# Two wide attention stages of a decoder kernel, looped one batch at a time, written out as one stage

### What does this kernel compute?

```python
# self attention, rotary factors t on q and k (rotate_every_two folded into the weights by the kernel)
q = hidden_states @ Wq.T + bq;  k = hidden_states @ Wk.T + bk;  v = hidden_states @ Wv.T + bv
q = q * t + rotate_every_two(q) * t
k = k * t + rotate_every_two(k) * t
scores = jnp.einsum('bsh,bth->bst', q, k) / math.sqrt(128)
out = jnp.einsum('bst,bth->bsh', softmax(scores), v)
# x = layernorm(x + out)

# cross attention over ctx, masked
q = x @ Wq.T + bq;  k = ctx @ Wk.T + bk;  v = ctx @ Wv.T + bv
scores = jnp.einsum('bqd,bkd->bqk', q, k) / jnp.sqrt(256)
scores = jnp.where(attention_mask == 0, NEG, scores) + causal
out = jnp.einsum('bqk,bkd->bqd', softmax(scores), v)
# x = layernorm(x + out)

# then: a mixture of 8 experts, two attentions with 16 heads, and 6 layers of windowed attention and MLP
```

### What was edited?

The two looped stages become one stage, `stage_wide`, for 8 bodies (4 self, 4 cross) written out in the program without a loop. In each body the transposes and projections of the next body stand between the steps of the present one, the last tile's `pt` and `pv` move into the next body, and its normalization after that body's second step. qT, kT and v get two buffers; the copy of x and the separate buffers for x plus bias and for the sum go away, as these are now made in place in x. SyncE's first block issues only the identity and the first batch of x; the rest is issued in the stage's own block. The diff, cut to its core:

```diff
-def stage_wide_attention(nc, shared, stage, w, rope, cross):
+def stage_wide(nc, shared, w_self, w_cross, rope, load_later):
...
+        srcT = sb("srcT", [P, KC, S])
+        qT = sb("qT", [P, 2, KC, S])
+        kT = sb("kT", [P, 2, KC, S])
+        v = sb("v", [P, 2, TB, D])
...
-        steps = [("xin",), ("xt",), ("q",), ("k",), ("v",)]
-        for t in range(TB):
-            steps.append(("s", t))
-            if t >= 1:
-                steps.append(("pt", t - 1))
-            if t >= 1:
-                steps.append(("pv", t - 1))
-        steps += [("pt", TB - 1), ("pv", TB - 1), ("ln",)]
-        banks = {"xt": (0, 1), "q": (2, 3), "k": (0, 1), "v": (2, 3)}
+        def body():
+
+            early = {0: [("xt", 1, 0), ("xt", 1, 1)], 1: [("q", 1, 1)], 2: [("k", 1, 1)], 3: [("v", 1, 1)]}
+            late = {0: [("q", 1, 0)], 1: [("k", 1, 0)], 2: [("v", 1, 0)], 3: []}
+            for n in range(TB):
+                off = -1 if n == 0 else 0
+                yield from [("s", 0, n), ("max", 0, n), ("pt", off, n - 1), ("e", 0, n), *early[n],
+                            ("pv", off, n - 1), *late[n]]
+                if n == 1:
+                    yield from [("ln", -1), ("bias", 1)]
+                if n == 2:
+                    yield ("norm", -1)
+                if n == 3:
+                    yield ("mask", 1)
+
+        full = list(body())
+        banks, ring = {}, 0
+        for step in full:
             kind = step[0]
-            if kind in banks:
-                for i in range(2):
-                    ps.fill(step + (i,), banks[kind][i])
+            if kind in ("xt", "pt"):
+                banks[step] = 2 + ring % 2
+                ring += 1
             elif kind == "s":
-                ps.fill(step, 4 + step[1] % 2)
-            elif kind == "pt":
-                ps.fill(step, 0 + step[1] % 2)
+                banks[step] = 4 + step[2] % 2
             elif kind == "pv":
-                ps.fill(step, 6 + step[1] % 2)
-
-        ps.finish(shared, NB)
+                banks[step] = 6 + step[2] % 2
+            elif kind in ("q", "k", "v"):
+                banks[step] = step[2]
+
...
+        phases, ps = [], None
+        for it in range(-1, BODIES + 1):
+            ps = Psum(shared, it, ps, True)
+            steps = [step for step in full if present(step, it)]
+            for key, bank in banks.items():
+                if present(key, it):
+                    ps.fill(key, bank)
+            ps.finish(shared, 1)
+            phases.append((steps, ps, it))
+
...
-            with sp.Fori(0, NB) as it:
-
-                key = ("s", 2)
-                sp.wait_ge(ps.sem_filled(key), ps.last_time(key, it))
-                sp.dma_start(srcT[:], w["ctxT"][it].rearrange("(c p) s -> p c s", p=P)).then_inc(src_ready, 16)
-                sp.dma_start(mask_int[:], w["mask"][it].partition_broadcast(P)).then_inc(mask_landed, 16)
+            def load_source(b):
+                sp.dma_start(srcT[:], w_cross["ctxT"][b].rearrange("(c p) s -> p c s", p=P)).then_inc(src_ready, 16)
+                sp.dma_start(mask_int[:], w_cross["mask"][b].partition_broadcast(P)).then_inc(mask_landed, 16)
+
+            load_later(sp, load_source)
+            for b in range(1, NB):
+                _, ps, it = phases[NB + b - 1]
+                wait_filled(sp, ps, ("v", 1, 1), it)
+                sp.wait_ge(keep_ready, b)
+                load_source(b)
 
...
+            for steps, ps, it in phases:
...
+                        c = step[2]
+                        if c == 0:
+                            if cross(j):
+                                pe.wait_ge(x_ready, j - NB + 1)
+                            elif j == 0:
+                                pe.wait_ge(shared["x_first"], 32)
+                            elif j == 1:
+                                pe.wait_ge(shared["x_rest"], 16)
+                        empty(step, it)
+                        for t in range(TB):
+                            mm = nc.tensor.transpose(ps.ap(step)[:, t * P:(t + 1) * P],
+                                                     x_all[:, tile(j, t), c * P:(c + 1) * P], ident[:])
+                        mm.then_inc(ps.sem_filled(step), 1)
...
+                            if j == 0:
+                                pe.wait_ge(weights_ready, 1)
+                            elif j == NB:
+                                pe.wait_ge(w["landed"], w["loads"])
+                            for c in range(KC):
+                                wait_drained(pe, ps, ("xt", off, c), it)
...
-                    if kind == "xin":
-
-                        key = ("pv", 0)
-                        act.wait_ge(ps.sem_drained(key), ps.last_time(key, it))
-                        nc.scalar.copy(xin[:], x_all[:, bass.ds(it * TB, TB), :]).then_inc(xin_ready, 1)
...
+            def load_later(sp, load_source):
+                for st in ORDER:
+                    for of, dst, src in loads:
+                        if of == st:
+                            sp.dma_start(dst, src).then_inc(landed[st], 16)
+                    if st == "a0":
+                        sp.dma_start(x_all[:, S // P:, :], x_tiles[:, S // P:, :]).then_inc(landed["x_rest"], 16)
+                    elif st == "x0":
+                        load_source(0)
+
             with nc.Block() as block:
                 @block.sync
                 def _(sp):
                     sp.dma_start(ident[:], ins["ident"]).then_inc(landed["x"], 16)
-                    sp.dma_start(x_all[:], ins["x"].rearrange("b (t p) d -> p (b t) d", p=P)
-                                 ).then_inc(landed["x"], 16)
-                    for st, dst, src in sorted(loads, key=lambda load: ORDER.index(load[0])):
-                        sp.dma_start(dst, src).then_inc(landed[st], 16)
-                    sp.wait_ge(landed["x"], 32)
+                    sp.dma_start(x_all[:, 0:S // P, :], x_tiles[:, 0:S // P, :]).then_inc(landed["x"], 16)
...
-            stage_wide_attention(nc, shared, "a0", a0, rope, cross=False)
-            stage_wide_attention(nc, shared, "x0", x0, None, cross=True)
+            stage_wide(nc, shared, a0, x0, rope, load_later)
```

More of the change, by code:

```diff
@@ L920, in stage_wide_attention @@
         rs_ready = sem("rs_ready")
-        y_ready = sem("y_ready")
-        steps = [("xin",), ("xt",), ("q",), ("k",), ("v",)]
-        for t in range(TB):
-            steps.append(("s", t))
-            if t >= 1:
-                steps.append(("pt", t - 1))
-            if t >= 1:
-                steps.append(("pv", t - 1))
-        steps += [("pt", TB - 1), ("pv", TB - 1), ("ln",)]
-        banks = {"xt": (0, 1), "q": (2, 3), "k": (0, 1), "v": (2, 3)}
-        for step in steps:
+        biased = sem("biased")
@@ new lines, in tile, with wait_filled, wait_drained, wait_filled_in_last_body @@
+        def tile(j, t):
+            return j % NB * TB + t
+        def wait_filled(eng, ps, key, it):
+            eng.wait_ge(ps.sem_filled(key), ps.count(key, it))
+        def wait_drained(eng, ps, key, it):
+            eng.wait_ge(ps.sem_drained(key), ps.count(key, it))
+        def wait_filled_in_last_body(eng, ps, key, it):
+            n = ps.in_last_body(key, it)
+            if n is not None:
+                eng.wait_ge(shared["filled"][banks[key]], n)
+        def wait_drained_in_last_body(eng, ps, key, it):
+            n = ps.in_last_body(key, it)
+            if n is not None:
+                eng.wait_ge(shared["drained"][banks[key]], n)
@@ L962, in empty @@
                 pe.wait_ge(ps.sem_drained(key), ps.before(key, it))
[L964 to L970, removed]
+            for steps, ps, it in phases:
                 for step in steps:
-                    kind = step[0]
+                    kind, off = step[:2]
+                    j = it + off
+                    w, src = (w_cross, srcT) if cross(j) else (w_self, xT)
@@ new lines, in _ @@
+                        mm.then_inc(ps.sem_filled(step), 1)
+                    elif kind in ("q", "k"):
+                        e = step[2]
+                        if kind == "q" and e == 0:
+                            if j == 0:
[4 more added lines that the diff above has]
+                                wait_drained(pe, ps, ("xt", off, c), it)
+                        if kind == "k" and e == 0 and cross(j):
+                            pe.wait_ge(src_ready, (j - NB + 1) * 16)
+                        empty(step, it)
+                        for c in range(KC):
+                            mm = nc.tensor.matmul(ps.ap(step), w["W" + kind][:, c, e * P:(e + 1) * P],
+                                                  (xT if kind == "q" else src)[:, c, :],
+                                                  start=c == 0, stop=c == KC - 1)
+                        mm.then_inc(ps.sem_filled(step), 1)
+                    elif kind == "v":
+                        i = step[2]
+                        if j == 0 and i == 0:
```

(162 more changed lines are left out.)

235 lines of the change are left out of this document (68 added, 167 removed).

### What does the profiler show before the change?

How to read it: one execution, slowest core, us unless ns; L and a number is a source line. 1 busy time by engine, 2 the same in 40 slices (tenths; PEclk the granted TensorE clock), 3 DMA queues, 4 the chain that set the end, 5 groups by cost and what they waited for, 6 DMA issues and landing times. The chain is left out here.

```text
span 4712.5 us, 87906 instructions
## 1 busy us (share of the span) xinstructions
PE 4406.3 (94%) x31376; PEld 2762.0 (59%) x31376; DVE 2949.1 (63%) x10294; ACT 2639.7 (56%) x6827; POOL 1190.7 (25%) x757
## 2 busy tenths in 40 slices
PE   4778999898999899999999999999999999999995
PEld 2445666565666555666666666666666666666663
DVE  1341222377777687777777777777777777777762
ACT  1221222366666567666666666666666666666660
POOL 0000000000000054333333333333333333333320
PEclk9998999999999999999999999999999999999997
DMA  4000000100000100010101110111001100110001
GB/s 153 7 20 0 0 0 0 52 2 4 17 22 8 42 21 19 20 46 24 37 19 47 28 35 17 47 28 37 17 21 44 39 21 20 46 34 27 19 15 38
DMA packets 78629, 128.54 MB, mean 27 GB/s; under 512 B 13858, under 2 KB 48404, under 8 KB 77844
## 3 DMA queue, kind: packets, MB, share of 16 engines
q1 hardware_dynamic: 78228, 123.28, 9.0%
HBM read 68.74 MB, written 4.19 MB: 15 GB/s over the span
## 5 line engine op out<-in xcount | busy, mean ns | idle before, releaser
L454 PE MATMUL psum<-f_wqkv,f_xsT 128*128 128x512 f32 x2304 | 1075.1, 595 | 4.1 <-ACT f_raw L591 2.7
L806 POOL TENSOR_TENSOR f_raw<-f_rot 128x512 f32<-128x512 f32 x384 | 487.4, 1269 | 1776.2 <-DVE f_rot L666 1776.2
L605 ACT ACTIVATE f_prob<-f_prob,f_nb,f_rq 128x128 f32<-128x128 f32 x1536 | 740.2, 488 | 9.3 <-DVE f_nb L715 8.4
L707 DVE CUSTOM_DVE_ANT_0 f_prob<-psum,f_band 128x128 f32<-128x128 f32 x1536 | 355.8, 286 | 524.2 <-issue 410.1
L454 PEld LDWEIGHTS psum<-f_wqkv,f_xsT 128*128 128x128 f32 x2304 | 400.4, 191 | 322.1 <-issue 317.5
L553 PE MATMUL psum<-f_xnT,f_w 128*128 128x512 f32 (+1 forms) x1152 | 526.8, 597 | 1.9 <-ACT f_xnT L626 1.1
L811 POOL TENSOR_TENSOR f_rn<-f_ss,f_half_pow 128x32 f32<-128x32 f32 x96 | 522.2, 5439 | 11.2
L589 ACT ACTIVATE f_sq<-psum 128x512 f32<-128x512 f32 x384 | 229.4, 597 | 254.5 <-PE psum L454 254.4
L730 DVE TENSOR_SCALAR f_prob<-f_prob,f_rs 128x128 f32<-128x128 f32 x1536 | 351.6, 292 | 13.7 <-DVE f_rs L724 0.2
L553 PEld LDWEIGHTS psum<-f_xnT,f_w 128*128 128x128 f32 (+1 forms) x1152 | 198.2, 179 | 276.2 <-issue 273.6
L571 ACT COPY f_pT<-psum 128x512 f32<-128x512 f32 x192 | 111.5, 581 | 434.3 <-PE psum L434 434.3
(11 more groups left out here) (226 smaller groups left out, 7879.9 us busy)
## 6 DMA issues: line engine op xcount, KB each, us to landing
f_v_near<-f_v SPq DMA_DIRECT2D x168, 256.0 KB, 3.7
f_wqkv<-in_Wqkv SPq DMA_DIRECT2D x36, 512.0 KB, 5.8
w_moe_W<-in_L_ffn_W SPq DMA_DIRECT2D x2, 4096.0 KB
f_w<-in_W SPq DMA_DIRECT2D x6, 1364.0 KB, 5.6
f_wo<-in_Wo SPq DMA_DIRECT2D x6, 1024.0 KB, 6.6
f_xs<-x_all SPq DMA_DIRECT2D x24, 254.0 KB
h_mask_int<-in_mask_BxSxS_ik SPq DMA_DIRECT2D x16, 256.0 KB, 2.6
f_w<-in_W SPq DMA_DIRECT2D x6, 640.0 KB
```

The costliest lines, as they stand in the source:

```text
L454: mm = nc.tensor.matmul(ps.ap(step), xsT[:, c, t * P:(t + 1) * P], wqkv[:, c, i * HALF:(i + 1) * HALF], start=c == 0, stop=c == KC - 1)
L605: ex = nc.scalar.activation(pr, pr, ACT.Exp, bias=nb[:, t % 2, h:h + 1], scale=rq8[:, t, h:h + 1], accum_out=sums[:, t % 2, h:h + 1])
L707: red = nc.vector.tensor_tensor_reduce(prob[:, (4 * n + 2 * j + i) % 16, :], ps.ap(key)[:, j * P:(j + 1) * P], band[:, min(t, 1), :], 1.0, ...
L806: nc.gpsimd.tensor_tensor(raw[:, (4 * t + i) % 8, :], rot[:, n % 2, 0, :], rot[:, n % 2, 1, :], ALU.add).then_inc(rope_done, 1)
```

### What were the times without the change?

| | before |
|---|---|
| median of 3 runs | 4715.07 us |
| profiled execution, its own time | 4714.29 us |
| its span in the profile | 4712.5 us |
| TensorE (PE) matmuls busy | 4406.3 us, 94% |
| VectorE (DVE) busy | 2949.1 us, 63% |
| ScalarE (ACT) busy | 2639.7 us, 56% |
| mean granted TensorE clock | 0.984 |
| first matmul of the kernel | at 49.77 us |

### What did the forecast say?

Up to the expert stage, bound by TensorE, badly used: 15 + 235 + 16 + 7 = 273, less 3, about 270 instead of 384.6 us; 4715 - 115 = 4600 us, range 4582 to 4622.

### Did it help?

Run time went down by 2.6%.

| | before | after |
|---|---|---|
| median of 4 runs | 4715.69 us | 4592.24 us (4589.14 to 4595.37) |
| profiled execution, its own time | 4714.29 us | 4590.09 us |
| its span in the profile | 4712.5 us | 4588.3 us |
| TensorE matmuls busy | 4406.3 us, 94% | 4384.5 us, 96% |
| first projection of the kernel | at 52.60 us | at 17.64 us |

The kernel is faster: the ratio of the runs is 0.9738, with a 95% interval of 0.9721 to 0.9755, which is 123 us less at the medians. The predicted 4600 us lies 8 us above it.

The account below looks back on a forecast made before the run.

Parts of the forecast that it names:

- what covers the softmax: Between a tile's scores and its transposes: the next batch's projections stand there, so the softmax chain should mostly be covered.
- 16 us of waits: In the eight bodies: 1.5 us each, behind ScalarE's copies in their first step, and 4 in the last, 16 in all.
- The start, estimated at 15 us: First projection at 15 us instead of 52.6, 37 less: first-stage weights landed near 13 to 15, about 1.5 of VectorE.
- TensorE's work was sized too high: TensorE in the two attentions: eight batches of 28.7 us, 230 against 245 before; 235 with slow-clock columns at the start.
- The tail before the expert stage: Normalization and copy before the expert stage's first transpose: stays at 7.25 us, taken as 7 in the sum.
- the rest of the kernel: Everything behind the expert stage's first transpose: does the same work, at 4327.9 us.
- the way to a slower kernel that the prediction named: 32 tile steps each wait about 3.7 us, 118 in all, and code arrives over 15 late: 4717 us; slower, chance 0.02.

### Why the prediction came close, and where its reasoning failed

**The main cause.** The kernel went from 4715.7 to 4592.2 us because TensorE, whose work and waits set the length of the two wide attentions, starts on them 35 us earlier, is idle 68 us less in them, and is busy 19 us less for the same matmuls, at a granted clock of 0.97 and not 0.94. The largest single part among those that were isolated is an order on ScalarE: the change copies a tile's transposed probabilities ahead of the next tile's exponential. That alone, put into the kernel before, took off 50.5 us (4665.8); taken back alone in the kernel after, it cost 45.8 (4638.0). The prediction did not name it. The new order removes waits for that copy, and slow matmuls with them: alone it took 36.4 us out of the waits and 11.6 us out of the busy time. The early start is worth 28.4 us alone and 30.3 undone (4688.7 and 4622.5). Spreading the next batch's projections between the steps is worth 26.1 (4618.4 with them in one piece).

The order brings most in the cross batches: alone it shortened one from 40.7 to 34.5 us, and a self batch from 36.7 to 32.7. The new stage with the old order on ScalarE did it the other way round: 37.4 us for a cross batch, 30.5 for a self batch.

| part of the change | undone in the kernel after | alone in the kernel before |
|---|---|---|
| ScalarE's copy ahead of the next exponential | +45.8 us | -50.5 us |
| loads issued behind the start | +30.3 us | -28.4 us |
| projections between the steps | +26.1 us | not run |
| writing out, one stage for two, no copy of x | not run | not run |

If the parts add up, the two that were run on the kernel before leave 4716 - 50.5 - 28.4 = 4637 us; with the whole change but the projections in one piece it was 4618.4. The 19 us between are left for the last row. The traces put them at places. From first projection to expert stage, the looped kernel with ScalarE's order takes 284.1 us and the written-out one with the projections in one piece 269.7. Of these 14.4 us about 6 lie in the batches (a self batch takes 32.7 against 32.2 us and a cross batch 34.5 against 33.5), and the other 8 at the boundary of the two stages, where TensorE waited 7.2 us for the copy of x. The first projection came at 24.42 us with the early start alone, and at 17.77 in the written-out kernel, as only the first batch of x is loaded ahead of the first stage's tables, and the transposes no longer wait for VectorE's preparation. With these 6.7 us the places make 21, where the runs leave 19. That split is read from traces and not isolated by a run.

**The step that failed: what covers the softmax.** The prediction saw 89.6 us of idle time in the two attentions, put most of it down to the softmax chain between a tile's scores and its transposes, and let the next batch's projections, which now stand there, cover it, but for 16 us of waits. The waits came out near that (7.9 us for the copies of the transposed x and 5.7 for those of the transposed probabilities, 13.6), but for another reason in the main. That the number was met is in this part luck. TensorE had not waited ahead of the transposes (4.0 us in all) but behind them, 58.4 us, for ScalarE's copy of their result; and that wait was mostly a matter of order. ScalarE was idle when the transposes ended, and stood at an exponential whose input was not there. The kernel before shows it in one step: transposes at 113.22, exponential at 114.34, copy at 115.23, product at 115.87 after 2.04 us of waiting. With only ScalarE's order changed the waits in 32 steps fell from 58.4 to 22.0 us with no projection in between; with the projections in place and the old order they were 46.3. The Trainium skill, PSUM — Partial Sum Buffer, section Engine vs sequencer instructions, states that ScalarE's queue is strictly first in, first out; the trace agrees, with the copy 0.89 us behind the start of the exponential though its input had been ready before that.

**The start, estimated at 15 us, came at 17.64.** The last table of the first stage landed at about 13.8 us, inside the 13 to 15 that were given, but VectorE's preparation took 3.8 us and not 1.5: one of its additions took 2.56 us where it takes 0.42 elsewhere. The timeline of the kernel after:

```profile
13.87 0.43 DVE L1149 TENSOR_TENSOR w_a_turned_Wq<-w_a_Wq 128x256 f32<-128x256 f32 x1 [11.48 <-DMA w_a_rope<-in_rope_pairs]
13.91 2.58 POOL L1263 TENSOR_TENSOR x_all<-x_all,w_a_bv 128x1024 f32<-128x1024 f32 x1 [13.47 <-DMA w_a_rope<-in_rope_pairs]
14.21 2.56 DVE L1150 TENSOR_TENSOR w_a_turned_Wq<-w_a_Wq 128x256 f32<-128x256 f32 x1
```

GpSimd's bias addition ran from 13.91 to 16.49, and the long addition of VectorE ended at 16.77, right behind it. The change had made the two fall together. Other kernels bear the reading out: with the loads issued early again, GpSimd's addition began at 49.26, behind VectorE's preparation, and the same addition of VectorE took 0.42 us; with the early start alone in the kernel before it took 0.42 too, at 19.93 with the loads in flight and GpSimd's addition at 23.72. In all four kernels where the two started together it took 2.56 or 2.57. No run moved GpSimd's addition alone. The Trainium skill, SBUF — State Buffer, section SBUF: two separate sides, states that a VectorE instruction with two SBUF inputs and a GpSimd instruction that reads SBUF lock one shared pair of ports exclusively, and that the later one blocks; these rows agree.

**TensorE's work was sized too high.** The prediction took 235 us from the first transpose, and took off 3 for what precedes the first projection: 232 from there on, where 224.0 were measured. With the start 2.6 us later than estimated, the waits 13.5 us and not 16, and a tail of 6.8 and not 7, this puts the expert stage at 261.9 us and not at 270. So the forecast lay 8 us too high, by this term. The prediction took a batch as 28.7 us from the lengths of single rows, 3.60 us for eight products. But rows that follow each other overlap: in the kernel before, the eight that start at 96.65 us are followed by the next at 100.08, 3.43 us later. An undisturbed self body of the kernel after takes 27.2 us:

```profile
60.33:87.56 27.23, 26.94 (x105) 17.61 (x104) 11.65 (x33) 7.29 (x16) 3.35 (x2) 1.00 0.00 1
```

**The terms that held.** The tail before the expert stage was 6.8 us where 7 had been taken; the rest of the kernel changed by 1.5 us of 4327.9. The loads in flight cost the stage about 1 us: with them issued early again it took 243.2 us and not 244.3. What the longer program costs by itself was not isolated, but TensorE's waits in the stage, whatever their cause, were 13.5 us in all. So the way to a slower kernel that the prediction named, late code and 3.7 us of waits in every step, did not come about.

**What the change left behind.** Two cross batches took 31.2 us and a third 29.5, where an undisturbed self batch took 27.2, because ScalarE's copies of the next transposed x stood behind an exponential that waited for VectorE. TensorE waited 2.0 us in each, and in one of them then ran 3.5 us at a granted clock of 0.51. With those copies first a cross batch took 27.2 us and the whole kernel 4580.2.

### What carries over to other kernels?

When the tensor engine waits for a short copy, look at what the copying engine did just before it: if it was idle and its preceding instruction was waiting for something later, the copy is queued in the wrong place. Here one swap took off 50.5 us, and spreading the projections over the steps was worth 26.1. Where a large diff also reorders a helper engine, put that order alone into the old kernel; here it explained more of the gain than any other part that was isolated. Add up back-to-back matmuls from start to start, not by the length of their rows.

### What did the runs show of the hardware?

- A wait of 2.0 us can be enough for TensorE to drop to its 1.2 GHz level: in one cross batch after, the granted clock was 1.00 up to the wait and 0.51 for the 3.5 us behind it, so that four matmul rows took 3.65 us and not 1.88. It is not certain to happen. In the same kernel the same wait was followed by 3.24 us for these four rows in one batch and by 1.96 in another, and in the kernel with the loads issued early again by 1.95, 3.02 and 3.47. In the kernel before, a self batch with waits of 1.8, 2.0 and 2.2 us in three of its steps shows a clock of 1.00 throughout. Regular waits of 0.7 to 1.1 us in every step, with the projections in one piece, went with a clock of 1.00 over the whole stretch up to the expert stage.
- Waits cost more than their length where they bring the clock down: taking 36.4 us of waits out of the kernel before also took 11.6 us out of the busy time of the same 824 matmuls.
- VectorE and GpSimd can hold each other up: an addition of VectorE that takes 0.42 us took 2.56 when GpSimd's addition of 2.58 us had started 0.3 us ahead of it.
- At a granted clock of 1.00 (2.4 GHz) a 128x512 fp32 row of the trace steps by 3.43 / 8 = 0.43 us. The Trainium skill, TensorE: Matmul & The Clock Gate, section "Wait — 56ns, not 53.3ns?", has 215.7 ns from start to start for 512 columns; these fp32 rows step by twice that, and no run here says why.
